# A gated Flamingo block on one core: sixteen expert tiles in place of eighteen, odd batches in a shared tile of three experts

## What was changed

A set of 24 batches takes 12 tiles and one of 8 takes 4. If two pairs of experts have odd numbers of batches, the two batches that are left over meet in the last tile of their set. That tile takes three steps, one for each expert, and every row has three gates, of which the one of the expert that it doesn't use is zero. The tiles no longer have a fixed number of steps, so `TILE_OF`, `STEP_AT` and `PASSES` take the place of n // 2. The sort puts the odd batches at the end and no longer fills slots, and the second set's router steps stand one step earlier in the loop.

```diff
@@ -30,9 +30,13 @@
 ROW = D + 8
 MEAN, RSTD, GA, GB, OFF_A, ON_A, OFF_B, ON_B = range(D, ROW)
 SETS = ((0, (QUARTERS - 1) * CELLS), ((QUARTERS - 1) * CELLS, CELLS))
-TILES = [n + 1 for _, n in SETS]
+TILES = [n for _, n in SETS]
 NT = sum(TILES)
-STEPS = 2 * NT
+
+PASSES = [3 if t + 1 in (TILES[0], NT) else 2 for t in range(NT)]
+STEP_AT = [sum(PASSES[:t]) for t in range(NT + 1)]
+TILE_OF = [t for t in range(NT) for _ in range(PASSES[t])]
+STEPS = len(TILE_OF)
 XBUF = 4
 ROW_AT, ROWS = {}, 0
 for _name, _n in (("ids", 24), ("slots", 26), ("odds", 12), ("classes", 2), ("batch0", 24), ("batch1", 8), ("index", 1)):
...
@@ -392,10 +396,21 @@
 
         def kind(n):
 
-            return (n + n // 2) % 2
+            return (pass_of(n) + TILE_OF[n]) % 2
+
+        def pass_of(n):
+            return n - STEP_AT[TILE_OF[n]]
+
+        def mixed(n):
+            return PASSES[TILE_OF[n]] == 3
+
+        def starts_tile(n):
+            return n < STEPS and pass_of(n) == 0
 
         def expert_of(eng, n):
-            k, t = set_of(n // 2)
+            if mixed(n):
+                return pass_of(n)
+            k, t = set_of(TILE_OF[n])
             eng.wait_ge(tab_set, k + 1)
             at = kind(n) * TILES[k] + t
             return eng.value_load(pick_t[k][0:1, at:at + 1], min_val=kind(n), max_val=kind(n) + 1)
...
@@ -575,7 +590,7 @@
                 half = P // NB
                 for b in range(NB):
                     r = sp.value_load(slot_t[k][0:1, NB * at + b:NB * at + b + 1], min_val=0, max_val=B - 1)
-                    sp.wait_ge(t_y, 2 * t + 2)
+                    sp.wait_ge(t_y, STEP_AT[t + 1])
                     wait(sp, t_out, 16 * (NB * t + b))
                     sp.dma_start(b_rows[bass.ds(r * S, S), :], xt[t % XBUF][b * half:(b + 1) * half, 0:D]).then_inc(t_out, 16)
 
...
@@ -897,7 +912,7 @@
 
             def h_high(t):
                 act_e.wait_ge(t_hturn, t + 1)
-                wait(act_e, t_up, 2 * t - 2)
+                wait(act_e, t_up, STEP_AT[max(t - 1, 0)])
                 nc.scalar.activation(hT_hi[t % 2], h_bank, ACT.Copy).then_inc(t_hhi, 1)
 
             def a_high(n):
...
@@ -907,13 +922,14 @@
 
             def functions(n):
 
-                t, b = n // 2, n % 2
+                t, b = TILE_OF[n], n % 2
                 act_e.wait_ge(t_b1, n + 1)
                 wait(act_e, t_turn, n - 1)
                 col = lambda k: xt[t % XBUF][:, k:k + 1]
                 one = (f_one[b], ACT.Gelu, col(ON_A)), (f_two[b], ACT.Tanh, col(OFF_A))
                 two = (f_two[b], ACT.Silu, col(OFF_B)), (f_one[b], ACT.Gelu, col(ON_B))
-                for dst, f, on in (one[::-1], two[::-1], two, one)[n % 4]:
+                three = tuple(((f_two[b], ACT.Copy, 0.0), (f_one[b], f, 1.0)) for f in (ACT.Tanh, ACT.Gelu, ACT.Silu))
+                for dst, f, on in three[pass_of(n)] if mixed(n) else (one[::-1], two[::-1], two, one)[t % 2 * 2 + pass_of(n)]:
                     last = nc.scalar.activation(dst, t1[b], f, scale=on)
                 last.then_inc(t_act, 1)
 
...
@@ -965,14 +981,14 @@
             a_high(2)
             functions(3)
             for n in range(4, STEPS + 1):
-                if n % 2 and (n + 1) // 2 < NT:
-                    h_high((n + 1) // 2)
+                if starts_tile(n + 1):
+                    h_high(TILE_OF[n + 1])
                 a_high(n - 1)
                 if n < STEPS:
                     functions(n)
                 if 6 <= n < 6 + CELLS:
                     late_strength(n - 6)
-                if n == 13:
+                if n == 12:
                     router_exp(1)
 
         @block.vector
...
@@ -1253,7 +1269,7 @@
                 link(V.tensor_tensor(G["cls"].rearrange("p (h c) -> p h c", h=2), both[:, :, 0, :], both[:, :, 1, :], ALU.subtract))
                 link(V.scalar_tensor_tensor(G["key"], G["cls"], 32.0, ids, ALU.mult, ALU.add))
                 square = G["square"][:, 0:m, :]
-                link(V.tensor_tensor(square, across(G["key"], m), along(G["key"], m), ALU.is_lt))
+                link(V.tensor_tensor(square, across(G["key"], m), along(G["key"], m), ALU.is_le))
                 link(V.tensor_reduce(G["rank"], square, AX.X, ALU.add))
 
             def sort_slots(k):
...
@@ -1263,11 +1279,20 @@
                 link(V.tensor_reduce(G["count"], G["eq"], AX.X, ALU.add))
                 link(V.tensor_tensor(G["odds"], along(G["count"], n), across(row_of("odds")[:, 0:n], 2), ALU.is_equal))
                 link(V.tensor_reduce(G["odd"], G["odds"], AX.X, ALU.add))
-                V.scalar_tensor_tensor(G["pad0"], G["cls"], 0.0, G["odd"][:, 0:1].to_broadcast([32, m]), ALU.is_ge, ALU.mult)
+                link(V.tensor_tensor(G["count"][:, 1:2], G["count"][:, 0:1], G["count"][:, 1:2], ALU.add))
+                V.tensor_tensor(G["end"], G["count"], G["odd"], ALU.mult)
+                V.tensor_tensor(G["move"][:, 0:1], G["count"][:, 0:1], G["odd"][:, 1:2], ALU.add)
+                link(V.tensor_tensor(G["move"][:, 1:2], G["count"][:, 1:2], G["odd"][:, 0:1], ALU.subtract))
+                link(V.tensor_scalar(G["move"], G["move"], -1.0, float(m), ALU.mult, ALU.add))
+                for j in range(2):
+                    V.scalar_tensor_tensor(G[f"pad{j}"], G["cls"], float(j), G["odd"][:, j:j + 1].to_broadcast([32, m]), ALU.is_ge, ALU.mult)
+                V.scalar_tensor_tensor(G["row1"][:, 0:m], G["rank"], G["end"][:, 0:1], G["move"][:, 0:1].to_broadcast([32, m]), ALU.is_equal, ALU.mult)
+                link(V.scalar_tensor_tensor(G["row2"][:, 0:m], G["rank"], G["end"][:, 1:2], G["move"][:, 1:2].to_broadcast([32, m]), ALU.is_equal, ALU.mult))
                 V.scalar_tensor_tensor(G["pay"], G["cls"], 32.0, row_of(f"batch{k}"), ALU.mult, ALU.add)
-                link(V.scalar_tensor_tensor(G["pad1"], G["cls"], 1.0, G["odd"][:, 1:2].to_broadcast([32, m]), ALU.is_ge, ALU.mult))
-                link(V.tensor_tensor(G["slot"], G["rank"], G["pad0"], ALU.add))
-                link(V.tensor_tensor(G["slot"], G["slot"], G["pad1"], ALU.add))
+                V.tensor_tensor(G["pad0"], G["pad0"], G["pad1"], ALU.add)
+                link(V.tensor_tensor(G["row1"][:, 0:m], G["row1"][:, 0:m], G["row2"][:, 0:m], ALU.add))
+                link(V.tensor_tensor(G["slot"], G["rank"], G["pad0"], ALU.subtract))
+                link(V.tensor_tensor(G["slot"], G["slot"], G["row1"][:, 0:m], ALU.add))
 
             def sort_place(k):
 
...
@@ -1278,17 +1303,11 @@
                 link(V.tensor_reduce(G["col"], hits, AX.X, ALU.add))
                 link(V.tensor_copy(turn[:, 0, :], G["col"].to_broadcast([32, 32])))
                 link(V.transpose(turn[:, 1, :], turn[:, 0, :]))
-                link(V.tensor_copy(G["row0"][:, 1:], turn[:, 1, 0:slots]))
+                link(V.tensor_copy(G["row0"][:, 1:1 + slots], turn[:, 1, 0:slots]))
 
             def sort_tables(k):
-
                 G, slots, tiles = homes[k], 2 * TILES[k], TILES[k]
-                for a, b in (("row0", "row1"), ("row1", "row2")):
-                    old, new = G[a], G[b]
-                    link(V.scalar_tensor_tensor(G["gap"][:, 1:], old[:, 2:], 0.0, old[:, 1:slots], ALU.is_equal, ALU.mult))
-                    V.tensor_copy(new[:, 1:2], old[:, 1:2])
-                    link(V.tensor_tensor(new[:, 2:], old[:, 2:], G["gap"][:, 1:], ALU.add))
-                v = G["row2"][:, 1:]
+                v = G["row0"][:, 1:1 + slots]
                 link(V.tensor_scalar(G["one"], v, 32.5, None, ALU.is_gt))
                 link(V.scalar_tensor_tensor(G["two"], v, 64.5, G["one"], ALU.is_gt, ALU.add))
                 link(V.scalar_tensor_tensor(G["gap"], G["two"], -32.0, v, ALU.mult, ALU.add))
...
@@ -1422,21 +1441,29 @@
                 dve.wait_ge(t_act, n + 1)
                 V.tensor_tensor(f_one[n % 2], f_one[n % 2], f_two[n % 2], ALU.add).then_inc(t_sum, 1)
 
+            def three_gates(t):
+
+                col = lambda k: xt[t % XBUF][:, k:k + 1]
+                V.tensor_tensor(col(OFF_A), col(OFF_A), col(GA), ALU.mult)
+                V.tensor_tensor(col(OFF_B), col(OFF_B), col(GB), ALU.mult)
+                link(V.tensor_tensor(col(ON_B), col(ON_B), col(GB), ALU.mult))
+                link(V.scalar_tensor_tensor(col(ON_A), col(ON_A), col(GA), col(ON_B), ALU.mult, ALU.add))
+
             def gate_col(n):
-                k = GB if kind(n) else GA
-                return xt[n // 2 % XBUF][:, k:k + 1]
+                k = (OFF_A, ON_A, OFF_B)[pass_of(n)] if mixed(n) else GB if kind(n) else GA
+                return xt[TILE_OF[n] % XBUF][:, k:k + 1]
 
             def add_b2(n):
-                rows = xt[n // 2 % XBUF][:, 0:D]
-                dve.wait_ge(t_hx, n // 2 + 1)
-                wait(dve, t_b2, n if n % 2 else 0)
+                rows = xt[TILE_OF[n] % XBUF][:, 0:D]
+                dve.wait_ge(t_hx, TILE_OF[n] + 1)
+                wait(dve, t_b2, n if pass_of(n) else 0)
```

(40 more changed lines are left out.)

## The computation

```python
def ffn(h, gate_w, gate_b, w1, b1, w2, b2):          # 3 experts, 2 are used
    ratio = mean(abs(h[:, 19:])) / (mean(abs(h[:, :19])) + 1e-8)      # per batch
    scores = softmax(concat([h, ratio]) @ gate_w + gate_b)
    top_val, top_idx = top_k(scores, 2)
    top_val = top_val / (sum(top_val) + 1e-8)        # weights: of each row
    pre = einsum('bsd,edf->ebsf', h, w1) + b1
    act = stack([tanh(pre[0]), gelu(pre[1]), silu(pre[2])])
    expert_out = einsum('ebsf,efd->ebsd', act, w2) + b2
    for i in range(2):
        j = top_idx[:, 0, i]          # experts: those of the batch's first row
        moe_out += top_val[..., i:i+1] * expert_out[j, batch]
    return moe_out

x = x + tanh(g_xattn) * xattn(layernorm(x), ctx, ...)
x = x + tanh(g_ffn) * ffn(layernorm(x), ...)
```

## Baseline

| what | value |
|---|---|
| time, median of 3 | 1587.94 us |
| the profiled execution's own time | 1585.78 us |
| its span in the trace | 1584.0 us |
| TensorE (PE) busy, share of the span | 1554.0 us, 98% |
| VectorE (DVE) busy | 1182.4 us, 75% |
| ScalarE (ACT) busy | 900.3 us, 57% |
| granted TensorE clock, mean | 0.997 |
| PE in the chain that ended last | 90% |
| 1440 to 1460 us: PE, DVE, ACT busy | 20.00, 14.93, 10.16 us |
| 1380 to 1400 us: PE, DVE, ACT busy | 18.77, 18.58, 10.79 us |
| load of half a tile (130 KB), issue to landing, median | 2.6 us |

### Profiler output for the unedited kernel

How to read it: one execution, slowest core, us unless ns; L and a number is a source line. 1 busy time by engine, 2 the same in 40 slices (tenths; PEclk the granted TensorE clock), 3 DMA queues, 4 the chain that set the end, 5 groups by cost and what they waited for, 6 DMA issues and landing times.

```text
span 1584.0 us, 32224 instructions
## 1 busy us (share of the span) xinstructions
PE 1554.0 (98%) x9356; PEld 1372.8 (87%) x9356; DVE 1182.4 (75%) x2359; ACT 900.3 (57%) x3415; POOL 660.3 (42%) x613
## 2 busy tenths in 40 slices
PE   6999999999999999999999999999999999899998
PEld 6888889889889888888988888988898887788886
DVE  5677776767778787777777777787887776787764
ACT  4555555555656555556555556656565656545443
POOL 4454444454545454444545454445454555200000
PEclk9999999999999999999999999999999999999999
DMA  5566555555565555566655555565556566411111
GB/s 188 153 199 191 160 180 169 179 172 174 171 196 173 173 174 172 170 182 194 198 179 161 184 154 179 174 192 188 171 169 187 164 204 210 140 45 44 43 48 28
DMA packets 260311, 254.56 MB, mean 161 GB/s; under 512 B 31088, under 2 KB 178800, under 8 KB 260208
## 3 DMA queue, kind: packets, MB, share of 16 engines
q1 hardware_dynamic: 240288, 218.32, 45.9%
q10 hardware_dynamic: 19920, 34.95, 6.0%
HBM read 177.08 MB, written 76.09 MB: 160 GB/s over the span
## 4 chain that ended last, share of the span: by engine, by line
PE 90%; DVE 5%; DMA 1%; POOL 1%; ACT 1%; issue 1%; SPq 0%; DVEq 0%; ACTq 0%
PE ps_kv L1562 8%; PE ps_kv L1564 8%; PE ps_kv L1563 8%; PE ps_q L1564 8%; PE ps_q L1562 8%; PE ps_q L1563 8%; PE ps_y L1564 7%; PE ps_y L1562 7%; PE ps_y L1563 7%; PE ps_s L1608 7%; PE ps_o L1562 3%; PE ps_o L1563 3%; PE ps_o L1564 3%; PE ps_kv L1582 2%; PE ps_s L1562 1%
## 5 line engine op out<-in xcount | busy, mean ns | idle before, releaser
L681 POOL TENSOR_TENSOR w_lo<-raw,w_hi 128x512 fp32r<-128x512 f32 x312 | 401.2, 1292 | 232.0 <-ACT w_hi L764 231.8
L1562 PE MATMUL ps_kv<-w_hi,kvt_hi 128*128 128x256 f32 x1024 | 295.9, 289 | 3.1 <-DVE work L1056 2.1
L676 POOL TENSOR_TENSOR ssq<-ssq,half 128x4 f32<-128x4 f32 x128 | 141.1, 1102 | 376.2 <-DVE ssq L1030 376.2
L1563 PE MATMUL ps_kv<-w_lo,kvt_hi 128*128 128x256 f32 x1024 | 290.5, 284 | 0.0
L1564 PE MATMUL ps_kv<-w_hi,kvt_lo 128*128 128x256 f32 x1024 | 290.5, 284 | 0.0
L785 ACT ACTIVATE parts<-ps_o 128x512 fp32r<-128x512 f32 x128 | 76.4, 597 | 321.8 <-PE ps_o L1564 314.9
L809 ACT ACTIVATE ps_tp<-ps_s,nmax 128x128 f32<-128x128 f32 x512 | 173.4, 339 | 84.0 <-DVE nmax L1075 83.8
L1562 PE MATMUL ps_q<-w_hi,kvt_hi 128*128 128x512 f32 x512 | 211.5, 413 | 1.4 <-DVE kvt_lo L1014 1.4
L1562 PE MATMUL ps_y<-w_hi,parts 128*128 128x512 f32 x512 | 204.2, 399 | 0.5 <-DVE parts L1051 0.5
L1564 PE MATMUL ps_y<-w_hi,parts 128*128 128x512 f32 x512 | 203.3, 397 | 0.0
L1562 PEld LDWEIGHTS ps_kv<-w_hi,kvt_hi 128*128 128x128 f32 x1024 | 197.0, 192 | 6.6 <-DVE work L1056 2.9
(11 more groups left out here) (333 smaller groups left out, 3433.1 us busy)
## 6 DMA issues: line engine op xcount, KB each, us to landing
raw<-in_L_xattn_Wq SPq DMA_DIRECT2D x128, 256.0 KB, 3.2
q_scratch<-work ACTq DMA_DIRECT2D x128, 256.0 KB, 2.4
work<-q_scratch SPq DMA_DIRECT2D x512, 64.0 KB, 2.3
raw<-in_L_xattn_Wo SPq DMA_DIRECT2D x128, 256.0 KB, 3.2
p_scratch<-work SPq DMA_DIRECT2D x128, 256.0 KB, 2.0
work<-p_scratch SPq DMA_DIRECT2D x512, 64.0 KB, 2.2
raw<-in_L_xattn_Wk SPq DMA_DIRECT2D x30, 256.0 KB, 3.1
raw<-in_L_xattn_Wv SPq DMA_DIRECT2D x30, 256.0 KB, 3.0
```

Of the source, the lines that this page charges most:

```text
L676: pow_ = lambda out, a, n: nc.gpsimd.tensor_tensor(out, a, half[:, 0:n], ALU.pow)
L681: nc.gpsimd.tensor_tensor(piece_home(w_lo, it, j), raw_piece(it, j), as_fp32(piece_home(w_hi, it, j)), ALU.subtract).then_inc(w_lo_set, 1)
L1562: mm(out, a_hi_, b_hi_, start=k == 0, stop=False)
L1563: mm(out, a_hi_, b_lo_, start=False, stop=False)
```

## A guess before measuring

TensorE was taken to bound the shortened stretch, its steps following without a gap. From 1587.9 us, 12.7 us were taken off and 0.3 us added, giving 1575.5 us, range 1573.3 to 1578.0 us.

## On the chip

The kernel now needs 0.5% less time.

| what | before | after |
|---|---|---|
| time, median of 5 executions | 1586.90 us | 1578.98 us |
| lowest and highest | 1585.28 to 1588.40 us | 1578.56 to 1579.60 us |
| profiled execution: its time, its span | 1585.78 us, 1584.0 us | 1578.56 us, 1576.7 us |

The ratio is 0.995, with a 95% interval of 0.9935 to 0.9964: the kernel is 7.9 us faster, where 11.4 us (1586.9 to 1575.5) were forecast, and the time lies above the range, which ended at 1578.0 us.

What follows compares the result with a forecast made beforehand.

Steps and rivals of the forecast that it cites:

- Two steps fewer save 12.7 us: Expert tiles on TensorE: 36 steps become 34 and 18 turns 16, removing 2 x 5.92 + 2 x 0.44 = 12.7 us.
- The mixed tile and the earlier table cost nothing: Four tiny gate operations fit VectorE's idle time; second set's table made at about 1481 us, leaving about 3 us of slack.
- The rival, a late first tile of the second set: VectorE blocks on that tile, TensorE stands for more than two steps, some 1589 us; no chance of its own given.
- The longer slot computation and the shorter table computation: First set's sort in the last attention iteration, VectorE nearly full: the two about cancel, 0.5 us allowed, 0.3 us in the sum.

## Afterwards

### Why the prediction was right in direction and wrong in size

- **Two steps fewer save 12.7 us: right.** This is why the kernel is faster. TensorE bounds the expert tiles, and from the first turn of activated rows to the last they take 206.9 us where they took 219.6 us, 12.6 us less. A step takes 5.90 us and a tile's turn 0.44 us.
- **The mixed tile and the earlier table cost nothing: right.** The four gate operations take 0.6 us in VectorE's free time. The second set's table is ready 8.4 us before it is needed, and TensorE's waits behind 1360 us went from 4.3 to 4.0 us. The rival, a late first tile of the second set, didn't happen.
- **The longer slot computation and the shorter table computation "about cancel, and I allow 0.5 us": this step failed** (the sum then took 0.3 us). By the durations of the operations alone the two do about cancel: the slots took 1.3 us more, and the tables would have taken 1.0 us less. But VectorE's small operations now met instructions of GpSimd: one copy took 1.05 us in place of 0.17 us, and the last operation of the tables 1.27 us in place of 0.15 us, so the tables saved nothing and VectorE had 2.3 us more to do in two units where it had been nearly full. TensorE, which had been busy without a break, stood for 1.9 us behind them, and the last iteration became 2.7 us longer. With the sort's old operations for the first set put back alone, both meetings were gone as well, and the last iteration took 75.6 us, against 78.0 us after the change and 75.3 us before it. So the sort is the cause of 2.5 of the 2.7 us; how they divide between the added operations and the meetings no run separates. Moving the sort's first piece into an earlier unit brought back only 0.4 us, but there, too, one of its operations met GpSimd (1.25 us in place of 0.15 us).
- **The prediction had no term for the attention loops, since the diff doesn't touch them: this was the second gap.** Smaller tables moved the buffers that are allocated behind them 128 bytes down, and every iteration became 0.154 us longer, 2.1 us over the loops. With the tables padded to their old size, and nothing else, an iteration took 82.400 us again; the kernel before with its buffers at the new addresses took 82.554 us an iteration and 1.0015 times as long in all, 2.4 us (0.5 to 4.4 us).
- **What is left.** Up to the 9th of attention's 128 units the profiled execution of after is 1.0 us behind that of before. In the six other traces this offset lies between -0.75 and +1.57 us in no order that follows the edits, so it is put down to single executions, without a run that shows its cause. The forecast also started from 1587.9 us, and with two more executions the median of before is 1586.9 us: from there the same sum gives 1574.5 us, so the higher start hid 1.0 us of the miss by luck. With the sort's old operations and the old addresses together attention took what it had taken before, within 0.1 us from the 9th unit to the 126th, and the kernel 1576.5 us (1572.1 to 1576.9), so nothing else in the change costs time there.

What stays open: which of the moved buffers matters and how. Between two marks of one iteration the twelve products that project q account for the difference (2.857 us against 2.835 us from the first of them to what follows, eight times an iteration; the other groups differ by 0.006 us at most, up and down), and neither of their operands was moved. Also open is why TensorE waited longer, and the granted clock fell, ahead of the expert tiles in some executions: 3.9 and 4.5 us in two of the traces, which took back part of what the undone parts gained in the times.

### What to carry to other kernels

Price what a change adds on an engine that is nearly full, even if it stands far from the stage that the change is for: here 2.7 us of a gain of 12.6 us were lost in another stage. The sum of the operations' own durations wasn't enough for that price: added and saved operations almost cancelled (1.3 us and 1.0 us), but in their new places two of them met instructions of GpSimd. So look at what the other engine runs at the place to which an operation moves. A change of a buffer's size is also a change of the addresses behind it. When a trace shows a stage that the diff doesn't touch running at another pace in every iteration, pad the buffer to its old size and compare again before looking for a reason in the program.

### What the runs showed of the hardware that was not expected

- Buffers that lie 128 bytes lower made an iteration of the same instructions 82.554 us instead of 82.400 us, in four traces against four, in both directions of the edit.
- A copy of 32x32 values on VectorE took 1.05 us in place of 0.17 us and ended 0.03 us behind the GpSimd instruction that ran at its start. A 1x12 operation with an int32 output took 1.27 us in place of 0.15 us in the same way, and a 32x1 one 1.25 us in place of 0.15 us. So a small operation can cost as much as a large one if it meets one on the other engine.
- The granted clock at one place of a kernel differs from one execution to the next. With the sort's old operations it was 0.50 from 1355 to 1360 us, the lower of its two levels (1.2 GHz of 2.4 GHz), while and after TensorE waited 3.3 us for VectorE; in the profiles of before and after the change it was 1.00 there.
